# A hardware loop over window pairs in place of unrolled code, and one transfer issued in another place

## The chip, the cores and the metric

The kernel runs on one core of a Trainium2 chip. Its five engines each follow an instruction stream of their own: TensorE (PE), VectorE (DVE), ScalarE (ACT), GpSimd (POOL) and SyncE (SP), which here only issues DMAs. They meet through semaphores. The metric is the device time of one execution in microseconds; lower is better.

## The reference

The input `x` is 4 batches of 128 rows of 128 numbers, `ctx_1024` is 4 x 2048 x 128. Three blocks with residuals follow each other: a Perceiver stack of six layers, one attention layer, and a recurrent cell with four steps.

```python
for l in range(L):          # L = 6, H = 16 heads of 64, one key/value head
    x = attention(x, None, ..., causal=True, bias, freqs) + x       # 128 keys and a null key
    x = attention(x, context, ..., causal=False, None, None) + x    # 2048 keys and a null key
    x = feedforward(x, ...) + x
out = layernorm(x, final_g, stable=True) @ proj_w
# in attention: q, k to unit length, sim = q k^T, softmax in float32, @ v, @ wo, layernorm
```

Six layers on four batches are 24 runs. The cross attention on 2048 context rows is the bulk of the work.

## The kernel before

A run is one layer on one batch; run n is layer n // 4 on batch n % 4. Runs are pipelined three deep in **windows** of 65 steps. In a window the core run does its cross attention, one tile of 128 keys by 512 queries (4 heads) a step, 64 tiles and one step for the null key. The run behind it ("back") ends: output projection and feed-forward. The run ahead ("front") is prepared: self attention, its queries, and keys and values from the context. There are 25 windows, and a last stretch for the tail.

A tile is, on PE, two matmuls of scores (line 1050, into one of three banks of `psS`); on ACT two exponentials of that bank, a rounded one into `PH` (line 885) and a full one into `P` (line 888); on DVE the difference `PL` (line 634); and six steps later on PE three matmuls into `psO` (lines 1098, 1099, 1101) from `PH` and `PL`.

`drive` (line 305) writes each engine's order. For every step it calls `core_step`, which emits the tile's instructions, and then the stages that the table PLAN_PE, PLAN_ACT, PLAN_DVE or PLAN_POOL names for that step. A first letter f, b or e says which run the stage gets. The first two and the last two windows are called one by one. The 22 between them come from the loop in line 321, 11 passes of two windows, two because buffers alternate by the parity of the run. Before, that loop is Python's: each window is emitted with its own instructions, and every wait compares with a number.

All waits are on counters that grow through the whole program, such as `n * TILES + t + 1` (line 631 and its like). In PE's `core_step` the first step of a window waits for seven: the queries (`ca_QT`), the keys from ACT and from DVE, their swapped copy (`kv_swap`), the null rows, the values, and a free bank.

SyncE has a program of its own (from line 332). `context(n)` loads the context of run n when the previous one is consumed. `swap(n, par)` waits until the keys of run n stand in `KT` and copies them within the chip's memory with both halves exchanged, by two DMAs (lines 377, 378). `query_weights`, `front_weights` and `back_weights` load a layer's weights into `W`; `back_weights` (lines 345, 346) must wait for `ff_w2`, the last use of the old ones.

Of the kernel before, what the change touches and what calls it, by code (L numbers as in the profile page):

```python
# [20 lines left out]
L, B, N, D = 6, 4, 128, 128  # L21
# [11 lines left out]
RUNS = L * B  # L33
# [29 lines left out]
def build(nc, x, ctxT, wpack, gcols, gout, null_k, null_v, tail_w, tail_cols, bo, emb,  # L63
          c_pack, out):
    with ExitStack() as ctx:
# [8 lines left out]
        def sem(name):  # L74
            if name not in sems:
                sems[name] = ctx.enter_context(nc.semaphore(name))
            return sems[name]
# [226 lines left out]
        def drive(eng, plan, stages, core_step=None):  # L304

            def window(core, back, front, tail=None):
                for s in range(STEPS):
                    if core_step is not None:
                        core_step(s, core, back)
                    for name in plan.get(s, ()):  # L310
                        if name[0] in "stu":
                            if name[0] == tail:
                                stages[name]()
                            continue
                        part = {"b": back, "f": front, "e": core}[name[0]]
                        if part is not None:
                            stages[name](*part)

            window(None, None, (0, 0), "s")
            window((0, 0), None, (1, 1))  # L320
            for k in range((RUNS - 2) // 2):
                window((k * 2 + 1, 1), (k * 2, 0), (k * 2 + 2, 0))
                window((k * 2 + 2, 0), (k * 2 + 1, 1), (k * 2 + 3, 1))
            window((RUNS - 1, 1), (RUNS - 2, 0), None, "t")
            window(None, (RUNS - 1, 1), None, "u")
            for s in range(STEPS, max(plan) + 1):
                for name in plan.get(s, ()):
                    stages[name]()


        @block.sync
        def _(sp):
            for dst, src in ((C[:], c_pack), (x_in, x.rearrange("b p d -> p b d")), (emb_sb[:], emb), (gcol[:], gcols), (nk, null_k),
                             (NV, null_v.rearrange("a l d -> a (l d)").partition_broadcast(128))):
                sp.dma_start(dst, src).then_inc(sem("consts_in"), 16)

            def query_weights(l):
                sp.dma_start(W[:, 0:W_SAO], wpack[l, :, 0:W_SAO]).then_inc(sem("w_query"), 16)

            def front_weights(l):  # L340
                sp.dma_start(W[:, W_SAO:W_CAO], wpack[l, :, W_SAO:W_CAO]).then_inc(sem("w_front"), 16)
                sp.dma_start(gsa[:], gout[l, 0].partition_broadcast(128)).then_inc(sem("w_front"), 16)

            def back_weights(l):
                sp.dma_start(W[:, W_CAO:W_END], wpack[l, :, W_CAO:W_END]).then_inc(sem("w_back"), 16)
                sp.dma_start(gca[:], gout[l, 1].partition_broadcast(128)).then_inc(sem("w_back"), 16)

            query_weights(0)
            front_weights(0)
            sp.dma_start(ctx_sb[:], ctxT[0]).then_inc(sem("ctx_in"), 16)  # L350

            sp.wait_ge(sem("bias_ready"), 2)
            sp.dma_start(biasW, ET[0:H, 0:256]).then_inc(sem("bias_out"), 16)
            sp.dma_start(biasM, ET[0:H, 256:384]).then_inc(sem("bias_out"), 16)
            sp.dma_start(bias0, ET[0:H, 384:512]).then_inc(sem("bias_out"), 16)
            sp.wait_ge(sem("bias_out"), 48)

            for i in range(2):
                sp.dma_start(toeplitz[i].rearrange("p (h n) -> p h n", n=N),
                             bass.AP(biasW.tensor, 256 * (H // 2) * i, [[1, 128], [256, H // 2], [1, N]])).then_inc(sem("bias_in"), 16)  # L360
            sp.dma_start(rowmax, bass.AP(biasM.tensor, 0, [[0, 128], [1, H * N]])).then_inc(sem("bias_in"), 16)
            for i in range(2):
                sp.dma_start(b0[NG * i:NG * i + NG, :], bass.AP(bias0.tensor, 0, [[QCOL, NG], [1, QCOL]])).then_inc(sem("bias_in"), 16)
            back_weights(0)
            sp.dma_start(TC[:], tail_cols).then_inc(sem("tail_in"), 16)
            sp.dma_start(bo_row[:], bo).then_inc(sem("tail_in"), 16)

            def context(n):

                sp.wait_ge(sem("kv_proj"), n * 4)  # L370
                sp.dma_start(ctx_sb[:], ctxT[n % B]).then_inc(sem("ctx_in"), 16)

            def swap(n, par):

                sp.wait_ge(sem("kv_KT_a"), n + 1)
                sp.wait_ge(sem("kv_KT_v"), n + 1)
                sp.dma_start(KT[0:64, par, 1, :], KT[64:128, par, 0, :]).then_inc(sem("kv_swap"), 16)
                sp.dma_start(KT[64:128, par, 1, :], KT[0:64, par, 0, :]).then_inc(sem("kv_swap"), 16)

            for n in range(1, B):  # L380
                context(n)
                swap(n - 1, (n - 1) % 2)
            for l in range(1, L):
                context(l * B)
                swap(l * B - 1, 1)
                sp.wait_ge(sem("ca_proj"), l * B * 2)
                query_weights(l)
                front_weights(l)
                context(l * B + 1)
                swap(l * B, 0)  # L390
                context(l * B + 2)
                swap(l * B + 1, 1)
                sp.wait_ge(sem("ff_w2"), l * B)
                back_weights(l)
                context(l * B + 3)
                swap(l * B + 2, 0)
            swap(RUNS - 1, 1)
            sp.wait_ge(sem("ca_proj"), RUNS * 2)
            sp.dma_start(TW, tail_w).then_inc(sem("tail_in"), 16)
            sp.wait_ge(sem("sa_qk"), RUNS * NG)  # L400
            sp.dma_start(x_late, x.rearrange("b p d -> p b d")).then_inc(sem("tail_in"), 16)

            for b in range(B):
                sp.wait_ge(sem("y_ready"), b + 1)
                sp.dma_start(out[b], x_late[:, b, :]).then_inc(sem("out"), 16)
            sp.wait_ge(sem("out"), 16 * B)
# [3 lines left out]
        def _(pool):  # L410
# [53 lines left out]
            def tail_power(t, tag):  # L464
                return lambda: power(t.rows.rstd[:], t.rows.ve[:], 1, tag + "_var", t.b + 1, tag + "_rstd")

            tail_stages = {f"{KEY[t.b]}_{tag}": tail_power(t, tag) for t in tails for tag in ("fin", "y", "y2", "z")}
            drive(pool, PLAN_POOL, {
                **tail_stages,
                "f_rot": f_rot, "s_null": s_null, "s_rows": s_rows, "s_mask": s_mask,  # L470
# [10 lines left out]
        def _(dve):  # L481
# [366 lines left out]
            for t in tails:  # L848
                on(t)
            drive(dve, PLAN_DVE, stages, core_step)  # L850

            for t in range(B):
# [5 lines left out]
        def _(act):  # L858
# [142 lines left out]
            for t in tails:  # L1001
                stages[f"{CELL[t.b]}_gates{t.b}"] = tail_gates(t)
                for c in range(4):
                    stages[f"{KEY[t.b]}_exp{c}"] = tail_exp(t, c)
                    stages[f"{KEY[t.b]}_back{c}"] = tail_back(t, c)
            drive(act, PLAN_ACT, stages, core_step)

            for t in range(B):
# [392 lines left out]
```

## Time and profile before

| what | value |
|---|---|
| time, median of 3 runs | 2764.08 us (2761.57 to 2764.91) |
| profiled execution, its own time | 2764.08 us |
| its span, from the first to the last instruction | 2762.4 us |
| mean granted TensorE clock | 0.976 |
| busy: PE, DVE, ACT, POOL | 91%, 84%, 74%, 22% |
| instructions recorded | 37958 |
| chain that ended last, by engine | DVE 40%, PE 29%, issue 17%, POOL 8%, ACT 6% |

Times of instructions come from the profiled execution. "Busy" leaves out waits, register and branch instructions and the issuing of DMAs. PE is TensorE's matmuls, PEld its weight loads, which run beside them. An idle time is put down to the instruction that released the engine.

### The profile page before, as it was taken

What the parts mean: (1) busy time and instruction counts of PE and PEld (TensorE: products, weight loads), DVE (VectorE), ACT (ScalarE), POOL (GpSimd) and SP (SyncE); (2) the same over time, 40 slices, a digit from 0 to 9 for tenths busy, and PEclk for the clock granted to TensorE, in tenths of its full rate; (3) what the DMA queues carried; (4) which work ended last, traced back from release to release, by engine and by line L of the source; (5) the groups of instructions that cost most, each with busy time, mean ns of one, the idle gap of its engine ahead of it and who ended that gap; (6) DMA issues with size and microseconds to landing.
All of it is one profiled execution on the core that took longest, in us unless ns stands there. A gap on an engine that the chain in (4) does not pass through costs nothing.

```text
span 2762.4 us, 37958 instructions
## 1 busy us (share of the span) xinstructions
PE 2512.1 (91%) x12652; PEld 1524.8 (55%) x12652; DVE 2309.9 (84%) x4427; ACT 2057.4 (74%) x3861; POOL 605.9 (22%) x392
## 2 busy tenths in 40 slices
PE   4799999999999999999999999999999999999876
PEld 2455555555555555555555555555556555555455
DVE  6689888888888888888898898888888888888875
ACT  2578787877878778778778878778787788787541
POOL 3312312212212213123123123122122131130000
PEclk7899999999999999999999999999999999999996
DMA  3000010000001001001001001001001000000000
GB/s 122 23 8 16 23 34 16 23 28 16 24 6 44 11 14 44 8 16 49 8 16 44 8 16 49 8 16 44 8 16 49 1 24 29 16 9 25 1 1 5
DMA packets 16573, 63.56 MB, mean 23 GB/s; under 512 B 2241, under 2 KB 7410, under 8 KB 11642
## 3 DMA queue, kind: packets, MB, share of 16 engines
q1 hardware_dynamic: 16378, 61.13, 6.9%
q8 instruction: 101, 1.65, 0.2%
q14 instruction: 94, 0.77, 0.1%
HBM read 48.25 MB, written 0.29 MB: 18 GB/s over the span
## 4 chain that ended last, share of the span: by engine, by line
DVE 40%; PE 29%; issue 17%; POOL 8%; ACT 6%; DMA 0%; DVEq 0%; SPq 0%; ACTq 0%; POOLq 0%
DVE PL L634 15%; PE psS L1050 7%; POOL rn L420 5%; PE psO L1098 4%; DVE rows_sb L613 4%; PE psO L1101 4%; PE psO L1099 4%; DVE rows_sb L605 3%; DVE ss L568 2%; POOL qs_all L461 2%; DVE oTs L618 2%; PE psL L1155 2%; DVE oT L618 2%; PE psL L1162 2%; ACT P L888 1%
## 5 line engine op out<-in xcount | busy, mean ns | idle before, releaser
L634 DVE TENSOR_TENSOR PL<-P,PH 128x512 fp32r<-128x512 f32 x1536 | 1126.1, 761 | 89.3 <-ACT P L888 68.9
L885 ACT ACTIVATE PH<-psS 128x512 fp32r<-128x512 f32 x1536 | 951.4, 619 | 147.4 <-PE psS L1050 125.6
L888 ACT ACTIVATE P<-psS 128x512 f32<-128x512 f32 x1536 | 958.4, 624 | 71.2 <-DVE PL L634 71.1
L1050 PE MATMUL psS<-QT,KT 128*128 128x512 f16 x3072 | 923.2, 384 | 0.9 <-ACT P L888 0.8
L1098 PE MATMUL psO<-PH,V 128*128 128x512 f32 x1536 | 876.6, 571 | 0.0
L1101 PE MATMUL psO<-PL,V 128*128 128x512 f32 x1536 | 606.9, 395 | 0.0
L1099 PE MATMUL psO<-PH,VL 128*64 128x512 f32 x1536 | 605.0, 394 | 0.0
L1050 PEld LDWEIGHTS psS<-QT,KT 128*128 128x128 f16 x3072 | 217.6, 99 | 338.3 <-issue 238.1
L1098 PEld LDWEIGHTS psO<-PH,V 128*128 128x128 f32 x1536 | 292.1, 190 | 178.2 <-ACT PH L885 10.0
L1101 PEld LDWEIGHTS psO<-PL,V 128*128 128x128 f32 x1536 | 288.2, 188 | 152.2 <-DVE PL L634 0.7
L420 POOL TENSOR_TENSOR rn<-ssc,neghalf 128x16 f32<-128x16 f32 (+2 forms) x73 | 231.7, 3174 | 354.3 <-DVE ssc L569 302.3
L420 POOL TENSOR_TENSOR front_rstd<-front_ve,neghalf 128x1 f32<-128x1 f32 x80 | 43.3, 541 | 1088.9 <-DVE front_ve L489 1088.9
L1099 PEld LDWEIGHTS psO<-PH,VL 128*64 128x64 f32 x1536 | 210.3, 137 | 41.2
L936 ACT ACTIVATE Ps<-psL 128x512 f32<-128x512 f32 x96 | 57.4, 598 | 155.9 <-PE psL L1050 155.9
L461 POOL TENSOR_TENSOR qs_all<-qsq,qs_all 128x1088 f16<-128x1088 f32 (+1 forms) x48 | 116.6, 2429 | 134.6 <-ACT qs_all L895 134.6
L613 DVE STREAM_TRANSPOSE rows_sb<-rcol 64x512 f32<-64x512 f32 x192 | 133.4, 704 | 5.3
L1176 PEld LDWEIGHTS psL<-W,ctx_sb 128*128 128x128 f32 x768 | 99.5, 193 | 25.2 <-issue 19.0
L907 ACT ACTIVATE qraw<-psL 128x512 f32<-128x512 f32 x96 | 57.3, 597 | 72.0 <-PE psL L1162 51.7
L1043 PE MATMUL psL<-ident,qs_all 128*128 128x128 f16 x768 | 52.2, 222 | 58.6 <-POOL qs_all L461 58.6
L1176 PE MATMUL psL<-W,ctx_sb 128*128 128x128 f32 x768 | 103.7, 278 | 1.1 <-ACT kraw L950 1.1
L1144 PE MATMUL psL<-Ps,Vs 128*128 128x512 f32 x192 | 101.2, 609 | 3.4 <-DVE Ps L670 3.4
L461 POOL TENSOR_TENSOR ks<-ksq,ks 128x1024 f16<-128x1024 f32 x24 | 58.6, 2441 | 204.2 <-ACT ks L960 204.2
(365 smaller groups left out, 2842.0 us busy)
## 6 DMA issues: line engine op xcount, KB each, us to landing
ctx_sb<-ctxT SPq DMA_DIRECT2D x24, 1024.0 KB, 4.8
KT<-KT SPq DMA_DIRECT2D x48, 256.0 KB, 3.7
W<-wpack SPq DMA_DIRECT2D x6, 1280.0 KB, 5.3
W<-wpack SPq DMA_DIRECT2D x6, 1088.0 KB, 7.3
W<-wpack SPq DMA_DIRECT2D x6, 576.0 KB, 5.5
KT<-biasM SPq DMA_DIRECT2D x1, 1024.0 KB
W<-tail_w SPq DMA_DIRECT2D x1, 832.0 KB
P<-biasW SPq DMA_DIRECT2D x1, 512.0 KB
```

What stands on the lines that cost most here:

```text
L420: nc.gpsimd.tensor_tensor(out_, in_, neghalf[0:out_.shape[0], 0:width], ALU.pow).then_inc(sem(done), 1)
L461: nc.gpsimd.tensor_tensor(half, whole, high, ALU.subtract).then_inc(sem(tag + "_lo"), 1)
L613: nc_v.transpose(rr, rc.unsqueeze(2).broadcast_to([64, QCOL // 32, 32])).then_inc(sem(tag + "_row"), 1)
L618: nc_v.tensor_tensor(dst[64 * odd:64 * odd + 64, 2 * g:2 * g + 2, :], bank[0:64, :].rearrange("p (c a n) -> p c a n", a=2, n=N)[:, :, odd, :],
L634: nc_v.tensor_tensor(PL[:, here, :], P[:, t % PSLOTS, :], PH[:, here, :], ALU.subtract).then_inc(sem("p_lo"), 1)
L885: nc_a.activation(PH[:, t % HSLOTS, :], bank, ACT.Exp, scale=SIM_SCALE).then_inc(sem("p_hi"), 1)
L888: nc_a.activation(P[:, t % PSLOTS, :], bank, ACT.Exp, scale=SIM_SCALE).then_inc(sem("ca_exp"), 1)
L1050: ins = mm(bank, keys[part], q, start=(part == 0), stop=(part == 1))
L1098: mm(bank, V[:, par, j, :], PH[:, here, :], start=False, stop=False)
L1099: mm(bank[0:DH, :], VL[:, par, j, :], PH[:, here, :], start=False, stop=False)
L1101: mm(bank, V[:, par, j, :], PL[:, here, :], start=False, stop=(j == KT_N - 1)).then_inc(sem("ca_pv"), 1)
L1176: ins = mm(psL[:, t % 2, a * 128:(a + 1) * 128], ctx_sb[:, k * 128:(k + 1) * 128], weights(W_CAKV, W_CAKV + 128), start=True, stop=True)
```

## The change

Two things change. In `drive`, the Python loop over the 11 pairs of windows becomes `eng.Fori`, a loop that the engine itself runs; PE, DVE, ACT and POOL each have one. The body is emitted once, with the counter k in a register. In SyncE's program, the loop over the layers 1 to 5 becomes a `Fori` too, and in it the swap of run l * 4 + 1 moves behind the wait for `ff_w2` and the two DMAs of `back_weights`.

```diff
             window(None, None, (0, 0), "s")
             window((0, 0), None, (1, 1))
-            for k in range((RUNS - 2) // 2):
+            with eng.Fori(0, (RUNS - 2) // 2) as k:
                 window((k * 2 + 1, 1), (k * 2, 0), (k * 2 + 2, 0))
                 window((k * 2 + 2, 0), (k * 2 + 1, 1), (k * 2 + 3, 1))
             window((RUNS - 1, 1), (RUNS - 2, 0), None, "t")
...
-            for l in range(1, L):
+            with sp.Fori(1, L) as l:
                 context(l * B)
...
                 context(l * B + 2)
-                swap(l * B + 1, 1)
                 sp.wait_ge(sem("ff_w2"), l * B)
                 back_weights(l)
+                swap(l * B + 1, 1)
                 context(l * B + 3)
```

On PE, this is the first seam of two windows in the built program before; the names in brackets are the semaphores that a row waits for.

```order
402 L1099 MATMUL psO<-PH,VL 64x512
403 L1101 MATMUL psO<-PL,V 128x512 [waits p_lo]
404 L1057 MATMUL psS<-QT,nkc 32x512 [waits null_ready,kv_swap,kv_v,kv_KT_v,ca_exp,kv_KT_a,ca_QT]
405 L1057 MATMUL psS<-QT,nkc 32x512 x7
406 L1098 MATMUL psO<-PH,V 128x512 [waits p_hi]
```

The same place in the changed program, which is now the head of the loop:

```order
403 L1101 MATMUL psO<-PL,V 128x512 [waits p_lo]
404 L321 UNCONDITIONAL_BRANCH
405 L321 ISA
406 L1067 REGISTER_ALU [waits ca_QT]
407 L1069 ISA [waits kv_KT_v,kv_KT_a]
408 L1070 REGISTER_ALU [waits kv_swap]
409 L1071 ISA [waits null_ready]
410 L1078 ISA [waits kv_v]
411 L1057 MATMUL psS<-QT,nkc 32x512 [waits ca_exp]
412 L1057 MATMUL psS<-QT,nkc 32x512 x7
413 L1097 ISA
414 L1098 MATMUL psO<-PH,V 128x512 [waits p_hi]
```

The matmuls stand in the same order. Before the null scores there are six instructions that compute in registers (ISA is one that fuses several such operations), and from there on one or two ahead of each tile's group of matmuls.

On ACT, the two exponentials of a tile before:

```order
181 L885 ACTIVATE PH<-psS 128x512 [waits ca_pv,ca_qk]
182 L888 ACTIVATE P<-psS 128x512 [waits p_lo]
```

and a tile inside the loop:

```order
184 L882 REGISTER_ALU
185 L884 REGISTER_ALU [waits ca_qk]
186 L885 ACTIVATE PH<-psS 128x512 [waits ca_pv]
187 L887 REGISTER_ALU
188 L888 ACTIVATE P<-psS 128x512 [waits p_lo]
```

Three register instructions came to the two exponentials, and one of them waits for the scores itself.

On SyncE, the DMAs of the middle of a layer before:

```order
40 L371 DMA ctx_sb<-ctxT 128x2048 [waits kv_proj]
41 L377 DMA KT<-KT 64x2048 [waits kv_KT_v,kv_KT_a]
42 L378 DMA KT<-KT 64x2048
43 L345 DMA W<-wpack 128x2560 [waits ff_w2]
44 L346 DMA gca<-gout 128x128
```

and in the changed program:

```order
48 L371 DMA ctx_sb<-ctxT 128x2048 [waits kv_proj]
49 L345 ISA [waits ff_w2]
50 L345 DMA W<-wpack 128x2560
51 L346 ISA
52 L346 DMA gca<-gout 128x128
53 L377 DMA KT<-KT 64x2048 [waits kv_KT_v,kv_KT_a]
54 L378 DMA KT<-KT 64x2048
```

The two copies of the keys went behind the weights of the back run.

Counted in the built program, one pass of the loop holds on PE 918 matmul instructions and 182 register instructions, on DVE 342 instructions of the engine, 130 waits that stand alone and 215 register instructions, on ACT 318, 124 and 166, on POOL 30 and 6. Before, the same two windows have the same engine instructions and no register instruction. Of the register instructions, 23 on PE, 10 on DVE and 10 on ACT carry a wait themselves. Each pass ends with one COMPARE_AND_BRANCH on each engine.

## Rows read from the trace of the kernel before

**Rows 1.** The page: span, and engines by busy share

```profile
span 2762.4 us, 37958 instructions
...
PE 2512.1 (91%) x12652; PEld 1524.8 (55%) x12652; DVE 2309.9 (84%) x4427; ACT 2057.4 (74%) x3861; POOL 605.9 (22%) x392
```

**Rows 2.** Busy time by stretch, each two windows long; columns as its head says

```profile
core 0: us, PE busy (x) PEld busy (x) DVE busy (x) ACT busy (x) POOL busy (x), PEclk, DMA share, GB/s
399.96:612.92 212.96, 200.57 (x1026) 121.21 (x1024) 182.89 (x343) 169.44 (x320) 49.44 (x31) 1.00 0.08 24
612.92:825.88 212.96, 200.60 (x1026) 121.23 (x1024) 182.87 (x343) 169.42 (x319) 49.40 (x31) 1.00 0.07 22
1038.85:1251.82 212.97, 200.60 (x1026) 121.22 (x1024) 182.89 (x343) 169.46 (x320) 49.45 (x31) 1.00 0.07 22
```

**Rows 3.** What PE waited for, 612.92 to 825.88 us: total, times, longest

```profile
engine line waited for: us in total, times, longest us
PE psL L1043 <- POOL qs_all L461: 3.5, 4, 1.5
PE psA L1035 <- DVE back_xn L491: 2.9, 2, 1.5
PE psL L1155 <- DVE oTs L618: 2.5, 2, 1.2
PE psL L1050 <- DVE oTs L618: 2.2, 2, 1.1
PE psS L1057 <- ACT P L888: 0.8, 2, 0.4
PE psL L1195 <- ACT qraw L907: 0.3, 2, 0.2
```

**Rows 4.** The seam of two windows in order of time: start, duration, instruction

```profile
620.75 1.94 ACT L903 ACTIVATE QT<-psL 128x1024 f16<-128x1024 f16 x2
...
622.13 0.61 PE L1050 MATMUL psS<-QT,KT 128*128 128x512 f16 x2
...
623.04 0.40 PE L1101 MATMUL psO<-PL,V 128*128 128x512 f32 x1
...
623.53 0.63 ACT L885 ACTIVATE PH<-psS 128x512 fp32r<-128x512 f32 x1
623.77 0.69 DVE L634 TENSOR_TENSOR PL<-P,PH 128x512 fp32r<-128x512 f32 x1 [1.12 <-ACT P L888]
...
623.81 0.61 PE L1057 MATMUL psS<-QT,nkc 128*32 128x512 f16 x8 [0.38 <-ACT P L888]
624.01 0.64 ACT L888 ACTIVATE P<-psS 128x512 f32<-128x512 f32 x1
...
624.38 0.28 DVE L721 TENSOR_TENSOR xs<-back_x,psA 128x128 f32<-128x128 f32 x1
...
624.49 0.66 ACT L878 ACTIVATE Pn<-psS 128x512 fp32r<-128x512 f32 x1
...
624.78 0.69 DVE L634 TENSOR_TENSOR PL<-P,PH 128x512 fp32r<-128x512 f32 x1
...
625.16 0.12 PEld L1050 LDWEIGHTS psS<-QT,KT 128*128 128x128 f16 x2 [0.28 <-issue]
...
626.31 0.12 PEld L1050 LDWEIGHTS psS<-QT,KT 128*128 128x128 f16 x2 [0.28 <-issue]
```

**Rows 5.** The page: DMA queues that carry instructions: packets, MB, share

```profile
q8 instruction: 101, 1.65, 0.2%
q14 instruction: 94, 0.77, 0.1%
```

**Rows 6.** DMA issues by tile: count, KB each, us from issue to landing

```profile
KT<-KT SPq DMA_DIRECT2D x48, 256.0 KB, 3.7
W<-wpack SPq DMA_DIRECT2D x6, 1280.0 KB, 5.3
...
biasW<-ET SPq DMA_DIRECT2D x1, 16.0 KB, 1.4
biasM<-ET SPq DMA_DIRECT2D x1, 8.0 KB, 1.5
```

**Rows 7.** GpSimd's first instructions in order of time

```profile
0.30 0.10 POOL L1394 MEMSET const-float32-0.0<- 128x1 f32 x1 [0.30 <-issue]
0.34 0.10 POOL L1394 MEMSET const-float32-1.0<- 128x1 f32 x1
0.37 0.10 POOL L1394 MEMSET const-bfloat16-1.0<- 128x1 bf16 x1
0.41 0.10 POOL L1394 MEMSET const-uint8-127<- 128x1 uint8 x1
0.80 0.12 POOL L411 MEMSET neghalf<- 128x17 f32 x1 [0.29 <-POOLq L1394]
0.85 0.15 POOL L412 MEMSET Vs<- 128x64 f32 x1
```

**Rows 8.** SyncE's DMA issues ahead of the same seam

```profile
612.93 0.46 SPq L377 DMA_DIRECT2D KT<-KT  x1
613.43 0.60 SPq L378 DMA_DIRECT2D KT<-KT  x1
616.50 0.33 SPq L345 DMA_DIRECT2D W<-wpack  x1
616.88 0.43 SPq L346 DMA_DIRECT2D gca<-gout  x1
```

## The prediction

> **What bounds the kernel now.** I read the busy shares first, then equal stretches of the trace, then PE's waits, then one seam of two windows in order of time. PE is busy for 91% of the span, DVE for 84%, ACT for 74% [rows 1]. Two windows, which the change makes one pass of its loop, take 212.96 to 212.97 us again and again, with PE busy for 200.6 us, DVE for 182.9 and ACT for 169.4, at the full granted clock [rows 2]. So the middle of the kernel is 11 equal passes, 11 x 212.96 = 2343 us, and 2762.4 - 2343 = 419 us lie outside the loop and keep their code. Within a pass PE stands idle for 212.96 - 200.60 = 12.4 us, and its list of waits accounts for 3.5 + 2.9 + 2.5 + 2.2 + 0.8 + 0.3 = 12.2 us of it in 14 waits [rows 3]. Everywhere else PE goes from matmul to matmul: a tile's scores begin 1.15 us after the last tile's (625.16 to 626.31) [rows 4]. PE bounds about 94% of a pass. The rest is short chains of POOL, DVE and ACT for which it waits, and there each delay on any of these engines is a delay of the whole.
>
> **Part 1: the loop itself.** The change removes nothing from an engine's work: the matmuls, activations and vector instructions of a pass are the same, in the same order. It adds a branch and register instructions.
>
> *The way back.* Each engine takes the backward branch ten times. The instructions come through DMA queues: 101 packets with 1.65 MB for one engine, which by the count of matmuls and loads (2 x 12652) is PE, and 94 packets with 0.77 MB for the others [rows 5], so 16 KB and 8 KB at a time. In unrolled code the next block can be asked for ahead. At a jump back by 1140 instructions (688 on DVE, 609 on ACT) the head of the body may have to be brought again, and nothing runs on that engine until it is there. The trace has no such jump. The nearest rows are the DMAs of the same size: 16 KB land after 1.4 us and 8 KB after 1.5 us [rows 6]. The bounds for one branch are 0 (the block is there, or what the engine has queued covers it) and 3 x 1.5 = 4.5 us (three engines stall one after the other). I take 1.5 us, because the engines reach the seam nearly together: the last scores of the window on PE at 622.13 and its first null scores at 623.81, ACT's last exponential of the old window at 624.01, DVE's last instruction at 624.38 [rows 4]. A stall of 1.5 us that begins on all three within 2 us is mostly one stall. Ten branches are 15 us, bounds 0 and 45. POOL's body is 36 instructions and SyncE's 32, within one block of 8 KB.
>
> The Trainium skill (Runtime: NRT & Kernel Launch, section Instruction fetch mechanics) speaks against the change here: a taken branch whose target isn't in the resident window stalls for a DMA fetch, and PE's instruction memory holds 2048 instructions, the other engines' 512. PE's 918 matmuls with a load each and 221 others would be 2057, over that by a little, and by the rule all three bodies are refetched; the packets of PE have the page's 16 KB, those of the other queue are half of it. By the rule's opposite the term would be 0 and the forecast 15 us lower.
>
> *Register instructions.* A pass has 182 on PE, 215 on DVE and 166 on ACT. No row shows one. The nearest are the closest starts of two instructions that need nothing of each other, POOL's first memsets, 0.03 to 0.05 us apart [rows 7]; I take 0.05 us for one. If the engine works through them while it has queued work, they cost nothing: in all but 12.4 us of a pass PE has a matmul running, and most register instructions stand in these stretches. If none is hidden on PE, they cost 182 x 0.05 = 9.1 us a pass, 100 us in 11 passes; on DVE 215 x 0.05 = 10.8 us and 118 us, but DVE is idle for 30 us of a pass [rows 2], so not all of it can show. My value is for the 14 waits of PE: each is the end of a chain, in which I count two register instructions that come after the event waited for, since 43 of them carry a wait of their own and so can't be done beforehand. That is 14 x 2 x 0.05 = 1.4 us a pass, 15 us in 11 passes. Bounds are 0 and 118 us. At the head of a window five of the waits that were plain before sit on register instructions now; four of them have long been satisfied there (the queries are in `QT` at 622.69, the end of line 903), so they only lengthen the gap of 0.38 us before the null scores [rows 4], which is part of the same sum.
>
> *Waits against a register's value*, on three of a tile's five matmuls, may be slower to start than those against a number. The same cover hides them, and I cost them at nothing; without cover they are in the upper bound above.
>
> **Part 2: the swap behind the weights.** Before, the two copies of the keys are issued at 612.93 and 613.43, and the weights at 616.50, when `ff_w2` allows it [rows 8]. A copy lands 3.7 us after its issue, the weights after 5.3 us [rows 6]: the keys are whole at 617.1, PE asks for them at 623.81 [rows 4], so there are 6.7 us of slack. After, the copies are issued behind the weights, at about 616.88 + 0.43 + 0.2 = 617.5 and 618.1. Alone they would land at 618.1 + 3.7 = 621.8, in time. But the weights occupy the same DMA engines until 616.50 + 5.3 = 621.8. Of the 3.7 us of the copies about 1.4 are what a small DMA needs anyway [rows 6], so 2.3 us are transfer, and behind the weights they end at 621.8 + 2.3 = 624.1: 0.3 us late. Bounds are 0 (both share the engines and slack suffices) and 621.8 + 3.7 - 623.81 = 1.7 us. It happens in the five layers of the loop: 1.5 us, bounds 0 and 8.5. Nothing else is queued on SyncE behind the wait for `ff_w2` but `context` of the next run (line 371), which waits for the next keys to be projected, well into the next window. The weights themselves leave at the same time as before, since the wait for `ff_w2` was the last to end in either order.
>
> **The sum.** The profiled execution took 2764.08 us, 1.7 us more than its span, and is also the median of the three runs. 2764.1 + 15 (ways back) + 15 (register instructions) + 1.5 (swap) = 2795.6; I say 2796 us.
>
> **The rivals.** What a measurement here can tell from no change is about 0.2%, 5.5 us.
>
> *Everything is hidden* (2764 to 2769 us). For it: PE has a matmul running in 94% of a pass, and its queue may hold more than 1.5 us of work at the branch. Against it: the seam is a place where PE already waits 0.38 us, for ACT.
>
> *The register instructions bind* (2880 us). If PE's stream has no lead over its matmuls, each of the 182 opens a gap: 2764 + 15 + 100 + 1.5 = 2880. For it: 1.15 us for five matmuls of 512 columns leaves no reserve. Against it: eight null-score matmuls and their eight loads go by in 0.61 us [rows 4], 0.04 us an instruction, so the stream can be read about three times as fast as a tile's ten instructions run in 1.15 us.
>
> *The stalls add up* (2826 us). The three engines don't stall together, since each depends on the others' results: 2764 + 45 + 15 + 1.5 = 2826. For it: ACT can only start on the new null scores after PE has given them, DVE after ACT [rows 4]. Against it: PE uses `PL` only six steps after the scores, some 6.9 us, so a late DVE need not stop PE.
>
> *Faster* (2755 us). The body of the loop stays in the instruction memory, and the 101 blocks that PE takes in today no longer hold it up. With 0.1 us a block, 22 of 25 windows save 9 us. It decides for faster only where the body is resident on every engine and register work is hidden. Against it: blocks end at another place in each pass, and yet three passes agree to 0.01 us [rows 2]; a held-up block would show there.
>
> **How the numbers follow.** Forecast (both costs partly exposed, 2778 to 2815) 0.47; hidden 0.14; register instructions bind 0.16; stalls add up 0.15; faster 0.08. The range reaches from 2766, which leaves out the faster case and half of the hidden one, to 2870, which takes in the added stalls and leaves out half of the case in which registers bind. Slower by over 0.2% (above 2769.6) holds the three costly cases and a part of the hidden one: 0.80; within 0.2% 0.13; faster 0.07.
>
> **What would show it.** A pass should take about 212.96 + 1.5 + 1.4 = 215.9 us, and the stretches outside the loop what they take now. Right on the branch: every second seam, the one with the branch, shows PE, ACT and DVE all without work for 1 to 2 us before their first instruction of the body, released by "issue", and the other seam doesn't. Right on the registers: PE's busy time of a pass stays 200.6 us, and its 14 waits grow by about 0.1 us each; a tile still takes 1.15 us. Wrong on them: the tile's 1.15 us grows in stretches without a wait, or DVE's consecutive differences spread. Right on the swap: only in the five seams after `back_weights` the null scores wait for a DMA. The forecast is wrong if the packets of instructions (195 now) fall far below that number, or if a pass is as long as today.

## The result, and the profile after

| | before | changed |
|---|---|---|
| median of the comparison, us | 2762.84 (2761.57 to 2764.91) | 2811.64 (2808.43 to 2814.73) |
| span of the profiled execution, us | 2762.4 | 2808.6 |
| mean granted TensorE clock | 0.976 | 0.971 |

The changed kernel is slower by 48.8 us: a ratio of 1.0176, 95% interval 1.0158 to 1.0194. The forecast was 2796 us, so the direction held and 16 us were missed. One execution of e9 below, at 5053.77 us, was disturbed as a whole and is left out of every figure.

The page of the changed kernel, its span, its engines and its DMA queues that carry instructions, against [rows 1, 5]:

```profile
span 2808.6 us, 44144 instructions
...
PE 2519.6 (90%) x12652; PEld 1529.2 (54%) x12652; DVE 2314.1 (82%) x4427; ACT 2057.7 (73%) x3861; POOL 613.8 (22%) x392
...
q8 instruction: 120, 1.97, 0.3%
q14 instruction: 163, 1.34, 0.1%
```

The engines do the same instructions in nearly the same time. Of the 46 us of the span, PE is busy for 7.5 (of which more below) and idle for the rest. The packets that bring instructions rose from 195 to 283, where bodies that stay in the engines' instruction memory would have made them fall: TensorE, ACT and DVE fetch theirs again. GpSimd's short body is the exception: its next instruction follows 0.2 to 0.3 us after each branch.

Where the time lies is told by the length of each window, taken from one start of the null scores to the next (TensorE, line 1057). Window n ends at the seam where run n begins. The branches are at the odd seams from 3 to 21, and at 5, 9, 13, 17 and 21 the layer's back weights and the copies of the keys are on the move as well; these are the "weights seams". The sums are of the profiled executions.

```
windows that end at                    before      changed   each
a weights seam (5)                      532.5       556.8    +4.9
the seam behind it (6, 10 ... 22; 5)    532.4       544.2    +2.4
another branch seam (3, 7 ... 19; 5)    532.4       541.3    +1.8
the rest (2, 4, 8 ... 20, 23; 7)        745.0       746.8    +0.3
all 22                                 2342.2      2389.1   +46.9
```

Outside the loop nothing changed (46.2 us of span against 46.9). An ordinary branch window is 1.8 us longer, of which 0.2 are in every window of the loop. More than three quarters of the loss (36 of 47 us) sits at the weights seams and in the window behind each.

Ordinary branch seam of the changed kernel, rows of the timeline (start, duration, engine, instruction, idle time before it), against [rows 4]:

```profile
409.71 0.40 PE L1101 MATMUL psO<-PL,V 128*128 128x512 f32 x1
...
411.89 0.62 PE L1057 MATMUL psS<-QT,nkc 128*32 128x512 f16 x8 [1.79 <-ACT P L888]
...
412.71 0.60 ACT L878 ACTIVATE Pn<-psS 128x512 fp32r<-128x512 f32 x1 [1.39 <-PE psS L1057]
...
414.80 0.69 DVE L634 TENSOR_TENSOR PL<-P,PH 128x512 fp32r<-128x512 f32 x1 [3.46 <-ACT PH L885]
```

The loop's own instructions at that seam (line, queue, operation, count, duration in ns least, median, most, first and last start):

```profile
L321 PEldq COMPARE_BRANCH  x1: 3717/3717/3717, 407.3 to 407.3; - x1
...
L321 ACTq COMPARE_BRANCH  x1: 45/45/45, 409.5 to 409.5; - x1
L321 PEldq FUSED_REGOPS  x1: 68/68/68, 411.2 to 411.2; - x1
...
L321 DVEq COMPARE_BRANCH  x1: 63/63/63, 411.4 to 411.4; - x1
L321 ACTq FUSED_REGOPS  x1: 56/56/56, 412.2 to 412.2; - x1
L321 DVEq FUSED_REGOPS  x1: 74/74/74, 414.6 to 414.6; - x1
```

TensorE's sequencer, the part that reads its instructions, is ahead of its matmuls. It reaches the branch at 407.3, and the matmuls already queued run until 409.71 + 0.40 = 410.11. The branch takes 3.72 us, to 411.06; six register instructions follow, and the null scores start at 411.89 after a gap of 1.79 us, where 0.38 us stood before [rows 4]. The timeline names ACT's `P` as releaser. That is an inference by time, and e5 below shows the gap where ACT has no loop at all. At all ten branch seams of this trace and of e1's the last queued matmul ends 2.76 to 2.78 us after the branch began, so what shows is the branch, plus about 0.8 us behind it, less 2.8. On DVE the branch itself lasts 0.06 us, but its next instruction comes 3.2 us later (411.4 to 414.6), on ACT 2.7 us later (409.5 to 412.2). Here TensorE, ACT and DVE each stall once, at different times, for about twice the 1.5 us I took.

A weights seam, same view. SyncE's four DMAs and TensorE's rows:

```profile
618.13 0.35 SPq L345 DMA_DIRECT2D W<-wpack  x1
...
618.66 0.34 SPq L346 DMA_DIRECT2D gca<-gout  x1
...
619.11 0.47 SPq L377 DMA_DIRECT2D KT<-KT  x1
...
619.63 0.60 SPq L378 DMA_DIRECT2D KT<-KT  x1
...
624.53 0.40 PE L1101 MATMUL psO<-PL,V 128*128 128x512 f32 x1
...
629.37 0.69 DVE L634 TENSOR_TENSOR PL<-P,PH 128x512 fp32r<-128x512 f32 x1 [3.21 <-issue]
...
629.88 1.05 PE L1057 MATMUL psS<-QT,nkc 128*32 128x512 f16 x8 [4.95 <-issue]
...
631.13 0.60 ACT L878 ACTIVATE Pn<-psS 128x512 fp32r<-128x512 f32 x1 [4.98 <-PE psS L1057]
...
631.88 0.63 PE L1101 MATMUL psO<-PL,V 128*128 128x512 f32 x1
```

Its chain of waits (start, duration, what):

```profile
619.63 7.75 DMA KT<-KT
627.38 2.50 issue
629.88 1.05 PE psS L1057 x8
```

Its branch on TensorE, and then stretches of 2 us of the seam (busy time by engine, TensorE's granted clock, DMA share, GB/s):

```profile
L321 PEldq COMPARE_BRANCH  x1: 6882/6882/6882, 622.2 to 622.2; - x1
```

```profile
618.00:620.00 2.00, 2.00 (x10) 1.15 (x8) 1.94 (x5) 1.85 (x4) 0.69 (x1) 1.00 0.46 92
620.00:622.00 2.00, 1.78 (x15) 1.06 (x14) 1.97 (x3) 2.00 (x5) 1.46 (x1) 1.00 0.97 353
622.00:624.00 2.00, 2.00 (x20) 1.37 (x17) 2.00 (x5) 1.91 (x3) 0.00 (x0) 1.00 0.78 230
624.00:626.00 2.00, 0.93 (x5) 0.37 (x3) 0.88 (x3) 2.00 (x5) 0.00 (x0) 1.00 0.94 262
626.00:628.00 2.00, 0.00 (x0) 0.00 (x0) 0.16 (x1) 0.15 (x1) 0.00 (x0) 0.84 0.14 29
628.00:630.00 2.00, 0.12 (x4) 0.12 (x8) 0.64 (x2) 0.00 (x0) 0.00 (x0) 0.50 0.06 16
630.00:632.00 2.00, 2.00 (x11) 0.75 (x7) 1.16 (x7) 0.87 (x2) 0.54 (x1) 0.50 0.00 0
```

The second copy lands 7.75 us after its issue, at 627.38, where it needs 3.7 us alone [rows 6]. Yet the null scores start 2.5 us later still. The branch began at 622.2 and took 6.88 us, to 629.04. In the trace's DMA records TensorE's 16 KB packet starts only at 626.4, 4.2 us after the branch, as the last copy packet ends (626.4); at the ordinary seam it starts after 1.3 us and takes 0.94 us. The other four weights seams agree: the weights' last packet ends 1.8 to 2.3 us after the branch, the copies' 4.2 to 4.6, and TensorE's starts after 4.0 to 4.3. So the fetch waited until nearly all the data in front of it had been moved. While TensorE stood, its granted clock fell to 0.50, 1.2 GHz. Behind the gap a matmul of `PL` took 0.63 us where it takes 0.40 [rows 4], until 634.05. That makes up the extra 2.4 us in the window behind, all but the 0.2 of every window, and it shows in the 7.5 us of busy time.

PE's longest waits in the changed kernel (total us, times, longest):

```profile
PE psL L1043 <- POOL qs_all L461: 66.4, 48, 9.6
PE psA L1035 <- DVE back_xn L491: 33.6, 23, 1.5
PE psL L1155 <- DVE oTs L618: 31.6, 24, 2.9
PE psS L1057 <- issue: 24.8, 5, 5.1
PE psL L1050 <- DVE oTs L618: 24.6, 25, 1.0
```

Before, `L1043` stood at 58.6, `L1035` at 33.6, `L1155` at 31.5, `L1050` at 26.8, and there was no wait for "issue" on line 1057. The chains that I expected to lengthen everywhere did so at one.

### The profile page after: what moved, and what is told of

Its sections match the earlier page's. It is cut to its first block, busy times and chain, and to the rows that moved or that the text cites. A ratio compares the mean times of both kernels' runs of the same rounds, so it can differ in the third digit from the quotient of the medians.

```text
span 2808.6 us, 44144 instructions
## 1 busy us (share of the span) xinstructions
PE 2519.6 (90%) x12652; PEld 1529.2 (54%) x12652; DVE 2314.1 (82%) x4427; ACT 2057.7 (73%) x3861; POOL 613.8 (22%) x392
## 4 chain that ended last, share of the span: by engine, by line
DVE 32%; PE 28%; issue 21%; POOL 10%; ACT 7%; DMA 2%; DVEq 1%; SPq 0%; ACTq 0%; POOLq 0%
DVE PL L634 11%; POOL rn L420 7%; PE psS L1050 6%; PE psO L1098 4%; PE psO L1101 4%; PE psO L1099 4%; DVE rows_sb L613 3%; ACT P L888 3%; DVE rows_sb L605 3%; DVE oTs L618 2%; ACT PH L885 2%; DVE ss L568 2%; PE psL L1155 2%; POOL qs_all L461 2%; PE psL L1162 2%
## 5 line engine op out<-in xcount | busy, mean ns | idle before, releaser
L1050 PE MATMUL psS<-QT,KT 128*128 128x512 f16 x3072 | 926.1, 385 | 0.8 <-ACT P L888 0.7
L1050 PEld LDWEIGHTS psS<-QT,KT 128*128 128x128 f16 x3072 | 215.1, 99 | 339.5 <-issue 247.0
L1043 PE MATMUL psL<-ident,qs_all 128*128 128x128 f16 x768 | 52.2, 222 | 66.4 <-POOL qs_all L461 66.4
L461 POOL TENSOR_TENSOR ks<-ksq,ks 128x1024 f16<-128x1024 f32 x24 | 58.6, 2441 | 204.2 <-ACT ks L960 204.2
```

The costliest lines, as they stand in the source:

```text
L461: nc.gpsimd.tensor_tensor(half, whole, high, ALU.subtract).then_inc(sem(tag + "_lo"), 1)
L1050: ins = mm(bank, keys[part], q, start=(part == 0), stop=(part == 1))
```

## The experiments

They ran in three batches, each with the kernel before on the same chip (medians 2766.09, 2765.20 and 2765.64 us). Differences below are to the batch's own. A difference of two medians carries some 4 us of uncertainty (the 95% intervals of most ratios reach 0.0013 to 0.0018 to either side), so small steps are read from windows of the traces.

### e1: all loops, the swap ahead of the weights as before

```diff
                 context(l * B + 2)
+                swap(l * B + 1, 1)
                 sp.wait_ge(sem("ff_w2"), l * B)
                 back_weights(l)
-                swap(l * B + 1, 1)
```

> The changed kernel with the swap issued ahead of the weights again, as in the kernel before; every loop stays. Theory F (fetch): on each backward branch PE's sequencer waits for a block of instructions, 3.3 to 4.1 us at five seams and 6.8 to 7.0 at the five where the back weights and, behind them, the copies of the keys occupy the DMA engines; PE's queued matmuls cover about 2.6 us. Without the copies behind the weights the wait at those five falls by the 2.3 us that the copies take, and the gap becomes too short for the half clock that followed it (about 2 us each): 5 x 4.3 = 21 us less, near 2790 us. Theory S (swap): PE waits for the late copies themselves, all that these seams cost over the others goes: 5 x 5.3 = 26 us less, 2785 us, and PE's branch takes 6.9 us as before. Theory R (registers): the order has nothing to do with it, 2811 us.

Measured: 2787.39 us, ratio 1.0078 (1.0063 to 1.0093), +21.3. Rows of its trace: TensorE's branch over the whole run, and the null scores of seam 5.

```profile
L321 PEldq COMPARE_BRANCH  x11: 83/3784/4303, 407.5 to 2558.8; - x11
```

```profile
627.01 0.62 PE L1057 MATMUL psS<-QT,nkc 128*32 128x512 f16 x8 [1.79 <-ACT P L888]
```

The same stretch of DMA, where the changed kernel has a share of 0.94:

```profile
624.00:626.00 2.00, 1.22 (x6) 0.54 (x5) 0.88 (x2) 2.00 (x5) 0.00 (x0) 1.00 0.01 4
```

No branch takes over 4.30 us, and seam 5 has the same gap of 1.79 us as an ordinary one. Without the copies behind the weights the fetch isn't late; that the seam is long by itself is refuted. What the weights alone would do to a fetch isn't shown: here their last packet ends 1.1 to 1.3 us after the branch, and TensorE's starts 1.1 to 1.6 us after it, hardly later than at the other seams (0.9 to 1.9). The total fell between the two expectations: ten branches cost a little less than the profile of the changed kernel suggested.

### e2: unrolled, the swap behind the weights

The second half of the change alone.

```diff
                 context(l * B + 2)
-                swap(l * B + 1, 1)
                 sp.wait_ge(sem("ff_w2"), l * B)
                 back_weights(l)
+                swap(l * B + 1, 1)
```

> The kernel before, unrolled, with only the swap moved behind the weights. Theory F: with nothing to fetch across a branch the copies are at most 0.3 us late: 2763 to 2766 us. Theory S: the five late copies cost the same as in the changed kernel, 5 x 5.3 = 26 us: 2789 us. Theory R: 2763 us.

Measured: 2781.05 us, ratio 1.0052 (1.0038 to 1.0065), +15.0. My expectation of next to nothing was wrong, and the rival's 2789 too high. SyncE's issues and the null scores of seam 5:

```profile
616.28 0.33 SPq L345 DMA_DIRECT2D W<-wpack  x1
...
617.70 0.60 SPq L378 DMA_DIRECT2D KT<-KT  x1
...
622.82 0.40 PE L1101 MATMUL psO<-PL,V 128*128 128x512 f32 x1
...
625.64 0.61 PE L1057 MATMUL psS<-QT,nkc 128*32 128x512 f16 x8 [2.43 <-issue]
```

Landing times of the second copy in that seam, and of the weights over the whole run (least, median, most):

```profile
DMA to landing us min/median/max: 7.6/7.6/7.6
```

```profile
DMA to landing us min/median/max: 6.0/6.2/8.5
```

The copy is issued at 617.70, as the prediction reckoned (617.5 and 618.1), but lands at 625.3, not 624.1, and the null scores follow 0.3 us later. Both transfers pay: the weights take 6.2 us instead of 5.3. Such a gap (2.4 to 2.7 us) costs 2.2 us per weights seam, 10.8 us over five; at three of them the clock also halves behind it (1.6 us each in the windows to seams 10, 18 and 22). Together that is 15.7 us in the profiled execution.

### e8: unrolled, the swap behind the wait for `ff_w2` but ahead of the weights

```diff
-                swap(l * B + 1, 1)
                 sp.wait_ge(sem("ff_w2"), l * B)
+                swap(l * B + 1, 1)
                 back_weights(l)
```

> The kernel before, unrolled, with the swap behind the wait for ff_w2 but ahead of the two DMAs of the back weights. With the swap behind both the time was 15.0 us above before. Theory T (the transfer of the weights is what the copies wait for): they are issued 3.6 us later than before and still land some 3 us ahead of their use: 2766 us. Theory W (the later issue itself, behind the wait for ff_w2, is what costs): 2781 us.

Measured: 2765.43 us, ratio 1.0001 (0.9992 to 1.0011). Issued late but first, the copies cost nothing, and no window is longer. So the 15 us of e2 come from standing behind 1280 KB on the same DMA engines, not from waiting for `ff_w2`.

### e3: unrolled, old order, the counter in a register

Every wait compares with a register, as in the loop, without a branch back.

```diff
-            window((0, 0), None, (1, 1))
+            window((0, 0), None, (1, 1)); kr = nc.alloc_registers('kreg', engines=[eng.engine]); nc.regs_mov(kr, 0)
             for k in range((RUNS - 2) // 2):
-                window((k * 2 + 1, 1), (k * 2, 0), (k * 2 + 2, 0))
-                window((k * 2 + 2, 0), (k * 2 + 1, 1), (k * 2 + 3, 1))
+                k = nc.snap(kr, min_val=0, max_val=10); window((k * 2 + 1, 1), (k * 2, 0), (k * 2 + 2, 0))
+                window((k * 2 + 2, 0), (k * 2 + 1, 1), (k * 2 + 3, 1)); nc.regs_alu(kr, kr, 1, op=mybir.AluOpType.add)
```

> The kernel before, unrolled, swap in its old place, but the counter of the 11 passes stands in a register on PE, DVE, ACT and POOL, so that all register instructions and waits against registers of the changed kernel are there and no backward branch. Theory F: the windows without a branch in the changed kernel are 0.18 us longer than before, 22 x 0.18 = 4 us: 2767 us. Theory R: the register instructions carry most of the 48.8 us: 2790 us or more. The prediction's term was 15 us: 2778.

Measured: 2770.84 us, ratio 1.0021 (1.0012 to 1.0030), +4.75. The wait that grew is the same one as in the changed kernel:

```profile
PE psL L1043 <- POOL qs_all L461: 66.2, 48, 9.6
...
PE psL L1155 <- DVE oTs L618: 32.7, 24, 4.0
```

Most windows take 106.65 to 106.73 us instead of 106.48. This is the price of all register instructions and of the waits against registers together, a third of the 15 us that I forecast.

### e4: the changed kernel with a hint to fetch the loop's head ahead

```diff
-            with eng.Fori(0, (RUNS - 2) // 2) as k:
+            with nc.Fori(0, (RUNS - 2) // 2, engines=[eng.engine], hint_back_edge=True) as k:
```

> The changed kernel with a prefetch hint for the backward branch at the head of each pass on PE, DVE, ACT and POOL (one instruction each). Theory F: if the hint brings the head of the body in time, PE's branch takes well under 1 us at all ten seams, and what is left is the registers' 4 us and at most 1.5 us of the swap: 2768 us. If the hint doesn't work or the cost isn't a fetch (theories S and R): 2811 us.

Measured: 2815.92 us, ratio 1.0180 (1.0165 to 1.0196), +49.8, no gain. At the first branch:

```profile
L321 DVEq COMPARE_BRANCH  x1: 90/90/90, 411.1 to 411.1; - x1
L321 DVEq BRANCH_PREFETCH_HINT  x1: 39/39/39, 411.7 to 411.7; - x1
```

The hint is executed at the loop's head, a whole pass ahead of the branch that it is for. DVE goes on 0.6 us after its branch instead of 3.2, ACT after 0.4 us instead of 2.7. On TensorE the branch still takes 3.2 to 3.6 us at ordinary seams and 5.7 to 6.9 at weights seams, and its packet still starts 0.8 to 1.3 us after an ordinary branch. At the weights seams it starts after 3.6 to 4.1 us, and once after 2.9, 1.7 us before the copies' last packet ends, so the copies don't hold it to their very end each time. DVE's and ACT's stalls are all but gone and the time did not fall: TensorE's gap at the seams is still there (1.65 us at the first, 4.89 at the second).

### e5, e6, e10, e11: one engine loops, the others are unrolled

Old order of the swap in all, and SyncE unrolled. The loops of POOL and of SyncE were not tried alone. The edit of e5, where `pair` emits the two windows of a pass; e10 has `PLAN_DVE`, e11 `PLAN_ACT`, and e6 `PLAN_DVE, PLAN_ACT, PLAN_POOL`:

```diff
-            for k in range((RUNS - 2) // 2):
-                window((k * 2 + 1, 1), (k * 2, 0), (k * 2 + 2, 0))
-                window((k * 2 + 2, 0), (k * 2 + 1, 1), (k * 2 + 3, 1))
+            def pair(k): window((k * 2 + 1, 1), (k * 2, 0), (k * 2 + 2, 0)); window((k * 2 + 2, 0), (k * 2 + 1, 1), (k * 2 + 3, 1))
+            if any(plan is p for p in (PLAN_PE,)): exec("with eng.Fori(0, (RUNS - 2) // 2) as k: pair(k)", dict(eng=eng, RUNS=RUNS, pair=pair))
+            else: [pair(k) for k in range((RUNS - 2) // 2)]
```

> The loop on PE alone; DVE, ACT, POOL and SyncE unrolled, the swap in its old place. With all loops and the old order the time was 2787.4 us against 2766.1 before, 21.3 us more, of which registers are about 4.7. Theory F (PE's own fetch decides: its sequencer is held up for 3.4 to 4.3 us a branch, of which queued matmuls cover some 2.6): all of the ten branches' cost stays, 2782 to 2786 us. Theory A (each engine's stall adds its share): a third of it stays, about 2772 us.

> The loops on DVE, ACT and POOL, PE and SyncE unrolled, the swap in its old place. Theory F: ACT's and DVE's stalls of about 3 us lie within the slack that PE has to its next need of them, only the registers stay: 2768 to 2771 us. Theory A: two thirds of the branches' cost stay, about 2780 us.

> The loop on DVE alone. Loops on DVE, ACT and POOL with PE unrolled cost 16.8 us; in that trace PE waited 0.6 us a pass for the front run's first norm (line 491, DVE), and chains of DVE, ACT and POOL were 0.35 us longer in a window without a branch. Theory D (DVE's fetch and its register work are nearly all of it): 2778 to 2782 us. Theory C (ACT's share is as large): 2773 us.

> The loop on ACT alone. Theory D: 2765 to 2768 us. Theory C: 2773 us.

```
who loops              us         ratio (95%)                difference
TensorE (e5)         2783.10   1.0064 (1.0047 to 1.0081)      +17.9
DVE, ACT, POOL (e6)  2781.97   1.0057 (1.0040 to 1.0074)      +16.8
DVE (e10)            2779.53   1.0052 (1.0035 to 1.0069)      +13.9
ACT (e11)            2765.45   1.0001 (0.9991 to 1.0010)       -0.2
all (e1)             2787.39   1.0078 (1.0063 to 1.0093)      +21.3
```

e5 came out as expected. The first branch seam in its trace, with ACT and DVE unrolled:

```profile
410.87 0.73 PE L1057 MATMUL psS<-QT,nkc 128*32 128x512 f16 x8 [2.26 <-issue]
```

The gap is TensorE's own. e6 missed: I had expected DVE's late start to stay hidden. The same seam there, and two of TensorE's waits over the whole run:

```profile
410.26 0.61 PE L1057 MATMUL psS<-QT,nkc 128*32 128x512 f16 x8 [0.38 <-ACT P L888]
...
414.33 0.69 DVE L634 TENSOR_TENSOR PL<-P,PH 128x512 fp32r<-128x512 f32 x1 [3.23 <-ACT P L888]
```

```profile
PE psL L1043 <- POOL qs_all L461: 65.1, 48, 9.6
...
PE psL L1035 <- DVE front_xn L491: 17.2, 14, 4.6
```

TensorE's gap is back at 0.38 us, but DVE is late by three microseconds, and this surfaces in the next window where TensorE waits for `front_xn`: 14 times instead of 4, 17.2 us instead of 10.6, 0.7 us more for each of ten branches. The rest of e6 and e10 is the registers' share (register instructions and waits against registers), which is DVE's: in both, windows without a branch take mostly 106.83 to 106.85 us, 0.36 more than the 106.48 of before. TensorE alone in registers (e5) has windows of 106.33, 0.15 less. Together that is the 0.2 us of e3. e5's 17.9 us hold some half clock too: behind four of its branches the window takes 107.6 to 107.9 us. e11 tells that ACT's loop is free: its next instruction comes 2.4 to 2.7 us after each branch there, and nothing waits for it.

The parts don't add: 17.9 (TensorE) + 16.8 (the others) = 34.7, but all of them together cost 21.3. The one hides the other: in e1 TensorE waits for `front_xn` only 4 times, as often as before, where e6 has 14.

```profile
PE psL L1035 <- DVE front_xn L491: 10.9, 4, 4.6
```

The likely reason is that TensorE, about 1.5 us late itself, asks for it so much later that DVE has caught up; that was not tried by itself.

### e9 and e12: passes of four windows

Four branches instead of ten, old order; the last pair stands behind the loop, and SyncE loops as in the changed kernel. All four branches are at weights seams.

```diff
+            def pair(k): window((k * 2 + 1, 1), (k * 2, 0), (k * 2 + 2, 0)); window((k * 2 + 2, 0), (k * 2 + 1, 1), (k * 2 + 3, 1))
-            with eng.Fori(0, (RUNS - 2) // 2) as k:
-                window((k * 2 + 1, 1), (k * 2, 0), (k * 2 + 2, 0))
-                window((k * 2 + 2, 0), (k * 2 + 1, 1), (k * 2 + 3, 1))
+            with eng.Fori(0, (RUNS - 4) // 4) as k: pair(k * 2); pair(k * 2 + 1)
+            pair((RUNS - 4) // 2)
...
-            for l in range(1, L):
+            with sp.Fori(1, L) as l:
```

> All engines loop with the swap in its old place, but a pass holds four windows: 5 passes and one pair of windows behind them, 4 backward branches instead of 10. Theory F: a branch costs 1.65 us (16.6 us in ten), so six fewer give 2787.4 - 10 = 2777 us. If the cost grew with the length of the jump, or came from the registers, it would stay at 2787 us.

> The loop with four windows a pass once more, for its profile: 5 passes, 4 backward branches, swap in its old place. Its first times were 2779.4 to 2782.6 us, 6 us below the loop with ten branches, so 1.0 us for each of the six that went. If the lengthening sits in the branch seams, the four branch seams are some 1.6 us longer than the others and the windows between as long as with ten branches (106.7 us); if it sits in the register work of every window, 106.8 us or more everywhere.

Measured: 2780.5 us, 1.0057 (1.0040 to 1.0073), and 2781.99 us, 1.0058 (1.0042 to 1.0075). e12 is the same kernel as e9, and the windows below are from its trace. That is +15.3 and +16.35 us: six branches fewer save 5 to 6 us, 0.8 to 1.0 us each instead of 1.65, which is hardly more than the uncertainty. The four that are left cost 1.4 to 1.6 us each at their seam, but two other things are dearer: the windows to seams 4, 8, 12, 16 and 20, the third of each pass, take 106.9 us (e1 106.7), and of the four windows behind a branch two are 1.6 us longer, the price of half clock in e2, and two 0.6 and 0.9. I expected 2777. Why the windows at 106.9 are longer, and two windows behind a branch at full clock, stays open.

### e7: the branch at the even seams

Nine branches, none at a weights seam, old order.

```diff
+            window((1, 1), (0, 0), (2, 0))
-            with eng.Fori(0, (RUNS - 2) // 2) as k:
-                window((k * 2 + 1, 1), (k * 2, 0), (k * 2 + 2, 0))
+            with eng.Fori(0, (RUNS - 4) // 2) as k:
                 window((k * 2 + 2, 0), (k * 2 + 1, 1), (k * 2 + 3, 1))
+                window((k * 2 + 3, 1), (k * 2 + 2, 0), (k * 2 + 4, 0))
+            window((RUNS - 2, 0), (RUNS - 3, 1), (RUNS - 1, 1))
...
-            for l in range(1, L):
+            with sp.Fori(1, L) as l:
```

> All engines loop, swap in its old place, but one window is taken out ahead of the loop, so that the branch falls on the even seams, to which no weights are loaded, 10 passes and 9 branches. If the weights' transfers lengthen the fetches, PE's branch takes less than the 3.4 to 4.3 us of the odd seams and the time falls below 2787.4 - 1.9 (one branch less) = 2785.5 us, towards 2778; if not, 2785.5 us.

Measured: 2797.19 us, ratio 1.0122 (1.0105 to 1.0139), +31.5, slower than any of the expected figures (2778 to 2785.5). The loop is line 322 here and the null scores are line 1059. TensorE's branches over the whole run, and the null scores behind the first:

```profile
L322 PEldq COMPARE_BRANCH  x10: 83/4584/4941, 514.0 to 2459.8; - x10
```

```profile
519.41 0.62 PE L1059 MATMUL psS<-QT,nkc 128*32 128x512 f16 x8 [2.62 <-issue]
```

The windows to a branch seam take 108.2 to 109.3 us (e1 107.9 to 108.8), and three windows behind one 108.3. The first branch takes 4.6 us, with no large transfer near it (DMA share 0.10, 0.02 and 0.06 in the 6 us around it). In the DMA records the first packet starts 0.4 us after the branch, and a second 16 KB packet follows (514.40 for 1.20 us, 515.08 for 1.99 us) before TensorE goes on; in e1 there is one. The first eight branches all have two such packets and take 4.5 to 4.9 us, with windows of 108.9 to 109.3. The ninth jumps to the same head with one packet, takes 3.8 us, and its window 108.2. So the price of a branch goes with the number of packets, and the place of the loop's head alone doesn't settle that number. What does stays open.

## Why the prediction was right or wrong

**What bounds the kernel.** Right. Windows without a branch kept their length but for 0.2 us, nothing outside the loop moved, and each idle time of TensorE at a seam showed in the window's length.

**The way back, 15 us.** The sum was right: e1 less e3 gives 21.3 - 4.75 = 16.5 us for ten branches, 1.65 us each. The step was right only in its result, which is luck: two of its sizes were wrong and cancelled. I took a stall of 1.5 us, the time of a 16 KB DMA, with nothing to cover it. The stall is 3.3 to 4.3 us on TensorE, and 2.8 us of queued matmuls cover most of it. "Mostly one stall" held in the amount: TensorE alone costs 17.9 us and all engines together 21.3. But DVE alone costs 13.9 (e10), so its stall is no part of TensorE's; the one covers the other. The signature was half right: TensorE, ACT and DVE do stop at every second seam, but for 1.8, 1.4 and 3.5 us and not all released by "issue".

The Trainium skill (Runtime: NRT & Kernel Launch, section Instruction fetch mechanics) says that a taken branch to a target outside the resident window waits for a DMA fetch of the target's page. The trace agrees: a 16 KB packet starts 0.9 to 1.9 us after each of TensorE's ten taken branches in e1, and instruction packets rose to 283. The same section has the fetch on a DMA queue of the engine's own. Here TensorE has one (q8), but q14 serves both DVE and ACT: its packets rise from 94 to 129 when DVE alone loops (e10) and to 130 when ACT alone does (e11). And a queue of its own did not keep TensorE's packet from starting 4.2 us after the branch at a weights seam.

**Register instructions, 15 us.** The step that failed is the size of the term: 4.75 us in e3. The row for one instruction was not far off (0.05 us; the median of the fused ones is 0.037 to 0.057 by engine, of the others 0.03 to 0.04). The count was wrong: I gave all 14 waits of TensorE two exposed ones each. Of the long waits only that of line 1043 grew, by 7.6 us in e3, while that of line 1050 fell by 2.7, and `L1035` and `L1155` stayed (33.6 and 31.5 before, 33.6 and 31.6 in the changed kernel). And it is DVE's register work, not TensorE's: e10 has the longer windows, e5 does not.

**Waits against a register's value at nothing.** Right for TensorE, of which it was said: e5's windows without a branch are not longer.

**The swap, 1.5 us.** The step that failed by most, and outside its own bound of 8.5 us: 15.0 us alone (e2). I let the weights land after the 5.3 us that they take alone and the copies transfer in 2.3 us behind them; together they take 6.2 us and 7.6. The copies land at 625.3 in a trace that is 0.2 us ahead of that of before, so 1.4 us later than the 624.1 I reckoned, and another 0.3 us pass until the null scores start. And I left out that a gap of 2.4 us on TensorE can be followed by half clock, which adds 1.6 us at three of five seams.

**The sum of the parts.** 21.3 (e1) + 15.0 (e2) = 36.3 us, and the changed kernel loses 48.8. The missing 12.5 us are of no part by itself. The medians leave them uncertain by several us, but the traces agree: the weights seams and the windows behind them hold 36.1 us in the changed kernel, against 9.4 in e1 and 15.7 in e2, which leaves 11.0. There the fetch for the branch waits until weights and copies have been moved (6.9 us on TensorE instead of 3.7), lets the null scores start only 2.5 us after the copies have landed, and leaves a gap of 4.95 us that is followed by half clock at every weights seam. I had priced both edits at the same seam and never asked whether they use the same DMA engines, although the upper bound of the copies rested on just that. "The null scores wait for a DMA in five seams" was right in place, but the DMA is the fetch. That the forecast was only 16 us off owes something to luck too: registers came out 10 us below their term, the swap 13.5 us above, the interplay of both edits, which stood at nothing, 12.5 us above, and the ways back 1.5.

**The rivals.** Hidden is refuted by e1, faster by the packets, registers bind by e3. "The stalls add up" is refuted as a mechanism by e5 and e6, though its number (2826) was as near as mine, 14 us off against 16.

## What to carry to other kernels

Before rolling code into a hardware loop, look at what the seam has in store: in this kernel the engine that bounds it needed more queued work than the 3.3 to 4.3 us of its branch and had 2.8, and the stalls of two engines cost little more together than the dearer one alone (21.3 us against 17.9). Then look at which transfers are in flight at that moment, since the branch needs a DMA too: two copies of 256 KB moved behind 1280 KB cost 15 us by themselves (e2) and some 24 to 27 us with a branch at the same seam (2811.64 - 2787.39 directly, 48.8 - 21.3 against each one's own before). Ordering a small urgent transfer ahead of a large one was free (e8), even when issued as late.

## What the runs showed of the hardware

- Where the body is fetched again, a taken backward branch takes 3.3 to 4.3 us on TensorE with one 16 KB packet (changed kernel's ordinary seams, e1, e5) and 4.5 to 4.9 with two (e7), 2.4 to 2.8 us on ACT and 2.8 to 3.5 us on DVE until the next instruction (e1, e6), 0.2 to 0.3 us on GpSimd, whose body has 36 instructions. The last, not taken, takes 0.083 us on TensorE.
- The DMA that brings instructions is held up by large transfers that were issued earlier: 4.0 to 4.3 us from the branch to its packet at the changed kernel's weights seams against 0.9 to 1.6 us at its ordinary ones. With the weights alone in front, which had some 1.2 us left at the branch, it was not (e1, branches of 3.4 to 4.0 us at weights seams).
- A hint to fetch the loop's head ahead worked on DVE (0.6 us instead of 3.2) and ACT (0.4 instead of 2.7), and not on TensorE.
- Behind gaps of 4.8 to 5.1 us on TensorE the granted clock was at 1.2 GHz at all five weights seams of the changed kernel, and the stretch at that clock cost some 2.2 us more; behind gaps of 1.7 to 2.9 us it fell at some seams and not at others (after 1.8 and 2.3 us in e5, not after 2.9 in e7). What decides between them is not settled here.
- One register instruction takes 0.03 to 0.06 us in the median of its kind, and those of TensorE in a loop body of 918 matmuls lengthened no window without a branch (e5).
- DVE and ACT fetch through one queue, in packets of 8 KB, TensorE through another, in packets of 16 KB.
